# Dense expert products moved in front of the first spread of the edge maxima

**Trace summary.** How to read it: one execution, slowest core, us unless ns; L and a number is a source line. 1 busy time by engine, 2 the same in 40 slices (tenths; PEclk the granted TensorE clock), 3 DMA queues, 4 the chain that set the end, 5 groups by cost and what they waited for, 6 DMA issues and landing times. The chain is left out here.

```text
span 2800.3 us, 38771 instructions
## 1 busy us (share of the span) xinstructions
PE 2513.5 (90%) x14444; PEld 1225.0 (44%) x14444; DVE 1849.2 (66%) x3073; ACT 1389.8 (50%) x1575; POOL 261.3 (9%) x248
## 2 busy tenths in 40 slices
PE   6995999999999999999867999787764997999998
PEld 4771222222222222222243555464543775666666
DVE  2554888888888888888448999354643664434663
ACT  1335999999999999999301111004300221223211
POOL 2220000000000000000020000131023212522000
PEclk9998999999999999999888999888986999999999
DMA  1212000000110000000102110000021000000000
GB/s 57 68 45 98 9 9 8 9 9 8 39 39 8 9 8 9 9 8 1 64 19 87 45 45 15 1 3 3 1 70 9 3 2 5 4 2 3 8 23 30
DMA packets 55105, 62.40 MB, mean 22 GB/s; under 512 B 19234, under 2 KB 45090, under 8 KB 54434
## 3 DMA queue, kind: packets, MB, share of 16 engines
q1 hardware_dynamic: 50594, 59.23, 6.7%
q0 software_dynamic: 4352, 1.06, 0.9%
HBM read 42.99 MB, written 17.27 MB: 22 GB/s over the span
## 5 line engine op out<-in xcount | busy, mean ns | idle before, releaser
L607 ACT ACTIVATE program_residual<-attention_s_ps,attention_neg_bound 128x1024 f32<-128x1024 f32 x684 | 712.9, 1117 | 37.1 <-PE attention_s_ps L525 20.6
L525 PE MATMUL attention_s_ps<-attention_q_stack,k_stacks 128*128 128x512 f16 x2048 | 519.9, 382 | 34.2 <-DMA attention_q_stack<-qk_scratch 24.3
L525 PEld LDWEIGHTS attention_s_ps<-attention_q_stack,k_stacks 128*128 128x128 f16 x2048 | 158.3, 98 | 515.6 <-ACT program_residual L607 242.7
L607 ACT ACTIVATE attention_probs<-attention_s_ps,attention_neg_bound 128x1024 f32<-128x1024 f32 x340 | 357.1, 1117 | 18.0 <-PE attention_s_ps L525 9.7
L537 PE MATMUL attention_o_ps<-program_residual,v_all 128*32 128x512 f32 x2736 | 329.0, 598 | 0.0
L631 DVE TENSOR_TENSOR attention_quad_sums<-attention_half_sums 128x1024 f32<-128x1024 f32 x256 | 313.6, 1225 | 8.8
L624 DVE TENSOR_TENSOR attention_half_sums<-program_residual 128x1024 f32<-128x1024 f32 x172 | 204.4, 1220 | 50.6 <-ACT program_residual L607 50.6
L624 DVE TENSOR_TENSOR attention_half_sums<-attention_probs,program_residual 128x1024 f32<-128x1024 f32 x172 | 204.4, 1219 | 42.9 <-ACT program_residual L607 42.9
L624 DVE TENSOR_TENSOR attention_half_sums<-program_residual,attention_probs 128x1024 f32<-128x1024 f32 x168 | 199.6, 1219 | 42.2 <-ACT attention_probs L607 42.2
L537 PE MATMUL attention_o_ps<-attention_probs,v_all 128*32 128x512 f32 x1360 | 163.5, 598 | 0.0
L2545 PE MATMUL dense_hidden_ps<-graph_normed,experts_w_sb 128*128 128x512 f32 x320 | 153.5, 605 | 9.4 <-ACT dense_hidden L2571 8.1
(11 more groups left out here) (447 smaller groups left out, 3250.3 us busy)
## 6 DMA issues: line engine op xcount, KB each, us to landing
k_stacks<-qk_scratch SPq DMA_DIRECT2D x64, 128.0 KB, 2.9
attention_q_stack<-qk_scratch SPq DMA_DIRECT2D x64, 128.0 KB, 2.9
expert_raw<-in_edges SPq DMA_DIRECT2D x16, 512.0 KB, 5.0
qkv_x_in<-in_x SPq DMA_DIRECT2D x8, 512.0 KB, 4.4
qk_scratch<-qkv_k_parts SPq DMA_DIRECT2D x32, 128.0 KB, 2.0
program_residual<-in_x SPq DMA_DIRECT2D x1, 4096.0 KB, 13.5
keys_scratch<-expert_key_chunk SPq DMA_DIRECT2D x8, 512.0 KB, 3.0
experts_w_sb<-in_ew SPq DMA_DIRECT2D x2, 2048.0 KB, 11.5
```

What stands on the lines that cost most here:

```text
L525: mm = nc.tensor.matmul(s_ps[:, n % AHEAD, i], kst[:, j, t * P:(t + 1) * P], qst[:, G % 2, j], start=True, stop=True)
L607: nc.scalar.activation(slot(n), s_ps[:, n % AHEAD], ACT.Exp, bias=nbias[:, h:h + 1], scale=1.0 / (QS * KS)).then_inc(exp_done, 1)
```

**Starting point.**

| what | value |
|---|---|
| median of 3 runs | 2805.02 us (2790.83 to 2811.74) |
| profiled execution, its own time | 2803.14 us |
| span in the profile | 2800.3 us |
| TensorE matmul busy | 2513.5 us (90%) |
| VectorE busy | 1849.2 us (66%) |
| ScalarE busy | 1389.8 us (50%) |
| GpSimd busy | 261.3 us (9%) |

**Task.**

```python
a_src = (h * att_src).sum(-1)
a_dst = (h * att_dst).sum(-1)
e = jax.nn.leaky_relu(a_src[src] + a_dst[dst], negative_slope=0.2)
e_max = jax.ops.segment_max(e, dst, num_segments=M)
...
w = jax.nn.softmax(topk_s, axis=-1)
out = jnp.zeros_like(x)
for ei in range(NUM_EXPERTS):
    g = jnp.where(topk_i == ei, w, 0.0).sum(-1)
    hh = jax.nn.gelu(x @ W1[ei] + b1[ei], approximate=False)
    out = out + g[..., None] * (hh @ W2[ei] + b2[ei])
```

**Change tried.** A first place of weight 16 is set ahead of the four turns' places, which have a weight of 12 each. The 48 half-steps of `max_sure` are shared out by weight, so 12 fall in front of the first `dst_row` and 36 in the four sure turns, nine a turn. ScalarE's answers to these twelve come ahead of its first two copies of spread rows. The half-steps keep their order, and none is added. The loop's own run (`later`) is as it was.

```diff
+    SURE_PLACES = (16,) + 2 * SURE * PLACES
...
+            def products(run, i, at, places):
+                for k in run.share(at, places):
+                    run.product(pe, k, i)
+
+            products(sure, None, 0, SURE_PLACES)
             for c in range(TURN):
                 dst_row(0, 0, c)
             for c in range(2):
                 a_rows(0, 0, c)
-
-            def products(run, i, at, places):
-                for k in run.share(at, places):
-                    run.product(pe, k, i)
...
             for n in range(2 * SURE):
-                edges(n, n % 2, sure, None, len(PLACES) * n, 2 * SURE * PLACES)
+                edges(n, n % 2, sure, None, 1 + len(PLACES) * n, SURE_PLACES)
...
+            for k in sure.share(0, SURE_PLACES):
+                sure.answer(act, k)
             for g in range(2):
                 copy_rows(0, 0, g)
             for n in range(2 * SURE):
-                edges(n, n % 2, sure, None, len(PLACES) * n, 2 * SURE * PLACES)
+                edges(n, n % 2, sure, None, 1 + len(PLACES) * n, SURE_PLACES)
```

**After the run.** New time over old: 0.9919, so faster.

| | before | changed |
|---|---|---|
| median | 2799.46 us (2789.56 to 2815.92, 19 runs) | 2775.59 us (2763.2 to 2788.52, 19 runs) |
| ratio | 1 | 0.9919, 95% interval 0.9902 to 0.9937 |
| span of the profiled execution | 2800.3 us | 2774.8 us |

The ratio is worth 22.7 us, with an interval of 17.6 to 27.4 us: faster by 0.8%. Instructions (38771) and busy times stay as they were (TensorE 2511.5 us, VectorE 1848.5 us); only the places of the work differ.

A forecast was written before the change was run, and what follows sets the result against it. The prediction took TensorE to set the pace of the edge-maxima turns. The turns were to give back 18 to 21 us and the front zero, so 2805 - 20 = 2785 us, range 2771 to 2799.

The forecast's parts named there:

- That TensorE paces the turns: Edge-maxima stage: a turn takes 33.3 us at TensorE's pace; VectorE waits about 10 us per turn, so TensorE can lose several.
- That the twelve all but fit the gap: Before the first spread: twelve half-steps take perhaps 24 to 25 us in a 23 us gap, delaying the spread 1 to 3 us.
- The rival in which the clock stays at about half for all twelve: Front at clock 0.53: twelve take 39 us, spread 15 to 18 us late, turns return 12, about 2810 us; slower: chance 0.03.
- That the work in front nets to zero, its lateness and the quicker start cancelling: Front: spread 1 to 3 us late, 6.3 us head to first column about 2 us shorter; booked as zero.
- That a turn gives back 4.5 to 5.2 us, 18 to 21 us in all: Four sure turns: twelve half-steps become nine, 5.2 us less TensorE work each, less some new VectorE waits.

**Why the prediction was right on the time and too high on the turns.**

The main cause of the gain is that twelve half-steps of TensorE's work (dense products of 1.72 us each) left four turns (eight columns of edges each) that TensorE paces, and went into a gap of about 23 us ahead of the first spread (TensorE's first matmuls of the stage, which fan out the destinations) in which it had nothing to do. A turn, counted from its first scatter to the next turn's, fell from 33.32 to 29.23 us. Each of the two halves of the change was taken alone. With nine half-steps a turn and the other twelve in a lump behind the fourth turn, the turns shortened just as much (33.3 to 29.2 us), the lump took 20.7 us and the time was 1.0012 of before (0.9991 to 1.0033). With twelve half-steps' worth of extra products in front and the turns left whole, the time was 0.9993 of before (0.9974 to 1.0013). Only both together gave 0.9919 (0.9902 to 0.9937).

**That TensorE paces the turns: right.** In a turn before the change TensorE worked 32.3 of 33.3 us and VectorE 20.9 us (the row gives the length, then busy time and count of TensorE, of its weight loads, of VectorE, ScalarE and GpSimd, and then TensorE's granted clock):

```profile
2174.91:2208.23 33.32, 32.33 (x170) 24.73 (x169) 20.87 (x60) 7.26 (x10) 11.03 (x12) 1.00 0.09 5
```

**That the twelve all but fit the gap: right.** They were forecast at 24 to 25 us and the first spread at 1 to 3 us late. They took 23.8 us, and the first spread started 0.7 us after its columns were ready, both a little under the forecast. The rival in which the clock stays at about half for all twelve did not come about: the granted clock was 0.63 in their first 8.4 us and 1.00 in the 15.4 us behind them. With twenty-four half-steps in front instead of twelve the surplus came due in full: VectorE waited 25.0 us for its first column instead of 4.6 us.

**That the work in front nets to zero, its lateness and the quicker start cancelling: a little too low.** The head, from columns ready to VectorE's first column, fell from 6.35 to 4.62 us with that lateness inside it, a gain of 1.7 us where none was booked. In the first spread the granted clock was 0.53 before and is 1.00 now:

```profile
2143.40:2147.40 4.00, 3.31 (x29) 3.10 (x28) 0.04 (x1) 1.19 (x2) 2.85 (x4) 1.00 0.07 8
```

With the extra products in front and no lighter turn that wait for the first column fell from 6.3 to 4.4 us, which shows the effect by itself. The Trainium skill, "TensorE: Matmul & The Clock Gate", section "What's actually happening", says that an idle array sits at 1.2 GHz and that sustained work brings it to 2.4 GHz. The trace agrees, with 0.50 through the idle gap of the kernel before and 1.00 behind the front's products now.

**That a turn gives back 4.5 to 5.2 us, 18 to 21 us in all: the step that missed, by its size.** Three half-steps are 5.16 us of TensorE, but a turn fell by 4.09 us. The forecast read VectorE's waits, some 10 us a turn, as room, and took off at most 0.7 us for new waits; that room is an average, and in single columns there was none. From the first scatter to the eighth of a turn, one half-step fewer saved 1.24 us (10.23 to 8.99 us, first turn) instead of 1.72 us. The column that lost its half-step shows it, before:

```profile
2178.87 0.46 PE L1868 MATMUL emax_scatter_ps<-emax_hi_rows,emax_lo_rows 128*128 128x128 f32 x2 [0.25 <-DVE graph_table L1914]
...
2179.39 1.88 PE L2545 MATMUL dense_hidden_ps<-graph_normed,experts_w_sb 128*128 128x512 f32 x4
...
2181.11 0.39 PE L1868 MATMUL emax_scatter_ps<-emax_hi_rows,emax_lo_rows 128*128 128x128 f32 x2
```

and in the changed kernel, with the next column behind it:

```profile
2168.27 0.46 PE L1870 MATMUL emax_scatter_ps<-emax_hi_rows,emax_lo_rows 128*128 128x128 f32 x2 [0.25 <-DVE graph_table L1918]
...
2169.20 0.46 PE L1870 MATMUL emax_scatter_ps<-emax_hi_rows,emax_lo_rows 128*128 128x128 f32 x2 [0.25 <-DVE graph_table L1918]
2169.64 0.49 PE L1840 MATMUL emax_dst_rows_ps<-program_ident,emax_columns 128*128 128x128 f32 x2
2170.13 0.46 PE L1870 MATMUL emax_scatter_ps<-emax_hi_rows,emax_lo_rows 128*128 128x128 f32 x2
```

It went from 2.24 to 0.93 us, and its next scatter now waits for VectorE's merge of the column before (`graph_table`), so part of what left the column comes back as that wait. From the eighth scatter to the first of the next turn, two half-steps fewer saved 2.85 instead of 3.44 us (23.09 to 20.24 us), because TensorE now waits there for VectorE's masks. The matmuls of two columns' source rows held TensorE for 1.78 us before (2193.43 to 2195.21) and hold it for 2.24 us now (2178.97 to 2181.21):

```profile
2178.97 1.95 PE L1848 MATMUL emax_a_rows_ps<-program_ident,emax_columns 128*128 128x128 f32 x16
2181.21 1.16 PE L1848 MATMUL emax_a_rows_ps<-program_ident,emax_columns 128*128 128x128 f32 x8 [0.29 <-DVE emax_masked L1955]
```

The two losses, 0.48 and 0.59 us, are the 1.07 us by which a turn fell short. The two ends of the four turns fell short too. Ahead of the first scatter, VectorE paces the first columns of the changed kernel, and two half-steps fewer saved 1.73 us instead of 3.44 us (18.68 to 16.95 us from first column to first scatter):

```profile
2150.20 1.16 PE L1848 MATMUL emax_a_rows_ps<-program_ident,emax_columns 128*128 128x128 f32 x8 [0.62 <-DVE emax_masked L1955]
```

Between the fourth and fifth turns' first scatters one half-step fewer saved 1.26 us. So the turns gave 3 x 4.09 + 1.73 + 1.26 = 15.3 us.

**The sum.** Turns 15.3 and head 1.7 us make 17.0 us shown, against 20 us forecast: the turns were put 3 to 6 us too high and the head 1.7 us too low, so that the forecast gain lies this near the measured one is in part luck. The forecast of 2785 us was also taken from a median of three runs, 2805.02 us; over 19 runs it is 2799.46 us, which is 5.6 us of the 9.4 us between 2785 and the measured 2775.59 us. The stretch from the stage's first instruction to its last turn's first scatter shortened by 17.8 us; the other 0.8 us lie before the columns are ready, and there (from the stage's first instruction to the columns) four profiles, one of them without work in front, agree at 23.0 to 23.2 us and the profile of before stands at 23.8 us. The measured gain, 22.7 us, has an interval of 17.6 to 27.4 us. Its lower end is just above the 17.0 us; what the remaining 5 to 6 us are stays open. They may be spread between executions: the stage began at 2119.7 to 2126.1 us in the five profiles, after code that is the same in all of them, and from the sixth turn's first scatter to the end all five took 457.4 to 459.0 us. No steady gain outside the stage is seen in them. The mean granted clock of the whole execution rose from 0.948 (29 runs of the kernel before) to 0.955 (19 runs of the changed one). About 0.005 of this lies in the 50 us around the gap, where it was 0.56 and is 0.83; the other 0.002 would be worth up to 6 us (an estimate, 0.002 of 2790 us), and whether it is chance or comes of the change no run here shows.

**What to carry to other kernels.**

Filler work between the steps of a stage was not free here, as the engine that ran it set the stage's pace. Where that is so, move the filler to that engine's idle gap ahead of the stage, and size it by the gap, counted from when the engine enters the stage, at the clock that it gets there. Twelve half-steps in a gap of 23 us cost 0.7 us of lateness here, and each one beyond them 1.7 us. Count the return at less than the work removed: two engines that alternate turn part of it into new waits (4.1 us from the first 5.2 us taken out of a turn, 3.1 us from the second).

**What the runs showed of the hardware.**

Idle time ahead of a stage also cost what came behind it here. After 37 us without work the first spread took 2.08 us for eight matmuls and, with products in front, 1.05 us, and the first column came about 2 us earlier. The time at the lower clock did not vanish but moved into the gap: the first three half-steps there took 8.3 us (granted clock 0.63) where three take 5.2 us at full clock.
